# Graph network of four layers: some gathered rows picked by one-hot products on TensorE instead of GpSimd's indirect DMAs

## The edit

In the 24 loop bodies of layers 0, 2 and 3 the first 3, 4 and 2 of the 32 steps of the body two ahead are no longer gathered by GpSimd. For each such step TensorE spreads the 128 source numbers over all partitions in PSUM, VectorE compares them with the 25 x 128 node numbers into 25 one-hot blocks in bfloat16, and TensorE multiplies each block with the layer's table, which is cut beforehand into three bfloat16 parts lying side by side (3 x 129, 3 x 128 or 3 x 136 columns), summing 25 products in one PSUM bank. VectorE adds the three parts into the ring's place. The source numbers come by DMA, from rows that the prologue now writes to HBM. To make room, layer 3's table moves to another buffer, some PSUM places move, and the cut of the table is worked at the start of each of the three layers.

```diff
+PICKS = {0: 3, 1: 0, 2: 4, 3: 2}
...
+            PN = PICKS[L]
+            PICK_HANDS = HANDS // PN if PN else 0
...
+            def landed(i, q, h):
+                made = PN if h == 0 else 0
+                return (i - q) * (8 * (HAND - made)) + 16 * HAND
...
-                            for j in range(HAND):
+                            for j in range(PN if h == 0 else 0, HAND):
...
+                    def pick_hots_of(i, q, k):
+                        dve.wait_ge(pick_row, i * PN + (k + 1))
+                        dve.wait_ge(picked, i * PN + (k - 1 + 2))
+                        row = spread_src.unsqueeze(1).broadcast_to([P, NB, P])
+                        dve.tensor_tensor(pick_hots[(q * PN + k) % 2], row, node_no[:].unsqueeze(2).broadcast_to([P, NB, P]), ALU.is_equal).then_inc(pick_hot, 1)
+
+                    def keep_pick(i, q, k):
+                        dve.wait_ge(picked, i * PN + (k + 1 + 2))
...
+                        got = ps[:, pick_banks[(q * PN + k) % 2], 0:3 * width].rearrange("p (j w) -> p w j", j=3)
+                        dve.tensor_reduce(ring[q][:, k, 0:width], got, AX.X, ALU.add).then_inc(pick_kept, 1)
...
                     def body(i, q, last):
                         for h in range(HANDS):
+                            if PN and not isinstance(i, int) and h % PICK_HANDS == 0 and h // PICK_HANDS < PN:
+                                pick_hots_of(i, q, h // PICK_HANDS)
...
                                 dve.tensor_tensor(a, a, ps[:, (h % DEPTH) * GPH + g, 0:W], ALU.add).then_inc(flushed, 1)
+                            if PN and not isinstance(i, int) and h % PICK_HANDS == 1 and h // PICK_HANDS < PN:
+                                keep_pick(i, q, h // PICK_HANDS)
...
+                    def spread_row(i, q, k):
...
+                        pe.wait_ge(pick_hot, i * PN + (k + 1))
+                        pe.matmul(spread_src, ones[0:1, :], pick_src[q][0:1, k * P:(k + 1) * P], start=True, stop=True).then_inc(pick_row, 1)
+
+                    def pick(i, q, k):
...
+                        pe.wait_ge(pick_hot, i * PN + (k + 2))
+                        pe.wait_ge(pick_kept, i * PN + (k + 1 + 2 * PN - len(set(pick_banks))))
+                        for b in range(NB):
+                            mm = pe.matmul(ps[:, pick_banks[(q * PN + k) % 2], 0:3 * width], pick_hots[(q * PN + k) % 2][:, b, :],
+                                           triple[:, b, :, :].rearrange("p j w -> p (j w)"), start=(b == 0), stop=(b == NB - 1))
+                        mm.then_inc(picked, 1)
+
                     def body(i, q, last):
                         for h in range(HANDS):
+                            picks = PN and not isinstance(i, int) and h % PICK_HANDS == 0 and h // PICK_HANDS < PN
+                            if picks:
+                                spread_row(i, q, h // PICK_HANDS)
                             pe.wait_ge(hot_ready, i * HANDS + h + 1)
...
                             mm.then_inc(multiplied, 1)
+                            if picks:
+                                pick(i, q, h // PICK_HANDS)
                             if h in stages[L] and not last:
                                 stages[L][h](i + 1, 1 - q)
```

More of the change, by code:

```diff
@@ L94, in build_gnn @@
         dst_rows = dram("dst_rows", (STEPS, P), BF16)
+        src_rows = dram("src_rows", (STEPS, P))
         hot_rows = dram("hot_rows", (STEPS // (BODY // 2) * P, BODY // 2 * P), BF16)
@@ L116, in build_gnn @@
         minus_p = sb("minus_p", [P, 1])
+        node_no = sb("node_no", [P, NB])
         ident = sb("ident", [P, P])
@@ L158, in build_gnn @@
         hW = tab[:, :, 0:D]
+        tab3 = A3[:, STEPS * KW - NB * RW:].rearrange("p (b w) -> p b w", w=RW)
         dve_chain = ctx.enter_context(nc.semaphore("dve_chain"))
@@ L303, in row_pass, with turned_scores @@
             acc = A1[:, 0:NB * W].rearrange("p (b w) -> p b w", w=W)
+            PN = PICKS[L]
+            PICK_HANDS = HANDS // PN if PN else 0
+            if PN:
+                src_in = [sem(f"L{L}_src_in{q}") for q in range(2)]
+                part_cut, part_left = sem(f"L{L}_part_cut"), sem(f"L{L}_part_left")
+                pick_hot, picked, pick_kept = sem(f"L{L}_pick_hot"), sem(f"L{L}_picked"), sem(f"L{L}_pick_kept")
+                pick_row = sem(f"L{L}_pick_row")
+                rest = hs[:] if L == 2 else tab3 if L == 3 else tab[:, :, 0:width]
+                chunks = ((0, 15), (15, NB)) if L == 0 else ((0, NB),)
+                cuts = 3 * len(chunks)
+                triple = A1[:, 3400:3400 + -(-NB * width * 3 // 2)].bitcast(BF16)[:, 0:NB * width * 3].rearrange("p (b j w) -> p b j w", j=3, w=width)
+                pick_src = [a_edge[:].rearrange("p c h -> p (c h)")[0:1, q * PN * P:(q + 1) * PN * P] for q in range(2)]
+                pick_home = {0: hs[:].rearrange("p b f -> p (b f)"), 2: A3[:, 3328:3328 + NP], 3: A3[:, 0:NP]}[L]
+                pick_hots = [pick_home[:, j * NP // 2:(j + 1) * NP // 2].bitcast(BF16).rearrange("p (b e) -> p b e", e=P) for j in range(2)]
+                pick_banks = (4, 5) if L == 2 else (4, 4)
+                spread_src = ps[:, 7 if L == 0 else 6, 0:P]
+            def landed(i, q, h):
+                made = PN if h == 0 else 0
+                return (i - q) * (8 * (HAND - made)) + 16 * HAND
+            spread_tops = ps[:, 6, 256:288] if L == 0 else ps[:, 7, 0:32]
+            def turned_scores(k):
+                return ps[0:BODY, 5, P:2 * P] if L == 0 else ps[0:BODY, 4, k * P:(k + 1) * P]
             LEAD = 2 if L == 1 else 1
@@ L358, in _, with load_src @@
                 def _(sp):
-                    if L == 2:
+                    def load_src(i, q):
+                        first = i * BODY
+                        rows = src_rows[first:first + PN, :] if isinstance(first, int) else src_rows[bass.ds(first, PN), :]
+                        sp.dma_start(pick_src[q], rows.rearrange("s e -> (s e)").unsqueeze(0)).then_inc(src_in[q], 16)
+                    if PN:
+                        for q in range(2):
+                            load_src(2 + q, q)
+                    if L == 2:
+                        if PN:
+                            with sp.Fori(0, BODIES // 2 - 2) as u:
+                                for q in range(2):
+                                    sp.wait_ge(pick_row, (u * 2 + q + 1) * PN)
+                                    load_src(u * 2 + q + 4, q)
+                            for q in range(2):
+                                sp.wait_ge(src_in[q], 16 * (BODIES // 2 - 1))
                         return
@@ L394, in _, with serve @@
                             sp.dma_start(borders[:, q, :, :].rearrange("s a e -> s (a e)"), runs[q * BODY:(q + 1) * BODY, :]).then_inc(borders_in[q], 16)
-                    with sp.Fori(0, BODIES // 2 - 1) as u:
-                        for q in range(2):
[L397 to L402, removed]
+                    def serve(i, q, more):
+                        if L < 2:
+                            sp.wait_ge(given, i * TURNS + 4)
+                            load(i + 2, q)
+                        if L == 0:
+                            store_hots(i)
+                        reload_dst(i + 1 if L == 3 else i)
+                        if PN and more:
+                            sp.wait_ge(pick_row, (i + 1) * PN)
+                            load_src(i + 4, q)
+                    if L == 3:
+                        reload_dst(0)
+                    with sp.Fori(0, BODIES // 2 - 2) as u:
+                        for q in range(2):
+                            serve(u * 2 + q, q, True)
+                    for q in range(2):
+                        serve(BODIES - 4 + q, q, False)
                     if L == 0:
                         store_hots(BODIES - 2)
-                    reload_dst(BODIES - 2)
+                    if L < 3:
+                        reload_dst(BODIES - 2)
                     if L == 0:
@@ L422, in _ @@
                         act.sem_inc(extras_ready, 2 * HANDS)
+                    if PN and L:
+                        for j in range(3):
+                            if j:
+                                act.wait_ge(part_left, j)
+                            act.copy(triple[:, :, j, :], rest).then_inc(part_cut, 1)
                     def weigh_edges(i, q):
@@ L473, in body @@
                             for h in range(HANDS):
-                                act.wait_ge(rows_of[q][h], (i + 2 - q) * (8 * HAND))
+                                act.wait_ge(rows_of[q][h], landed(i, q, h))
                                 act.sem_inc(act_turns, 1)
@@ L527, in _ @@
                         dve.sem_inc(dve_rows, 2 * HANDS)
+                    if PN:
+                        dve.sem_inc(pick_kept, 2 * PN)
+                    if PN and L:
+                        for j in range(2):
+                            dve.wait_ge(part_cut, j + 1)
```

(79 more changed lines are left out.)

## What the kernel has to compute

```python
h = jnp.maximum(_layernorm(x, axis=-1), 0.0)
# layer 0: softmax over the edges of each destination, one head
score = leaky_relu(h0 @ attn)[src]
ex = jnp.exp(score - segment_max(score, dst)[dst])
h_new = segment_sum(h0[src] * (ex / segment_sum(ex, dst)[dst])[:, None], dst)
# layer 1: the same with three heads, scores of source, destination and edge
# layer 2: the sum of normed rows (the products with W[k] come after the sum)
agg = segment_sum(h[src] * norm, dst)
# layer 3: eight heads, one maximum over all edges
msg = p[src] * (e / segment_sum(e, tgt)[tgt])[:, :, None]
out = segment_sum(msg, tgt)
```

## Where the time went without the edit

| | |
|---|---|
| median of 3 runs | 4778.98 us (4775.54 to 4786.4) |
| profiled execution | 4772.16 us, span 4770.4 us |
| TensorE matmuls busy | 2446.3 us, 51% |
| VectorE busy | 2215.0 us, 46% |
| ScalarE busy | 1460.8 us, 31% |
| GpSimd busy | 3213.6 us, 67% |
| mean granted TensorE clock | 0.608 |

### One profiled run, no edit

One profiled execution on the slowest core, in us unless ns is written; L12 is line 12 of the kernel. 1 busy time (PEld: TensorE's weight loads), 2 busy tenths in 40 slices (PEclk: granted clock), 3 DMA queues, 4 the chain that ended last, 5 costly groups with the idle time before them and its releaser, 6 DMA issues. The chain is left out here.

```text
span 4770.4 us, 65864 instructions
## 1 busy us (share of the span) xinstructions
PE 2446.3 (51%) x10228; PEld 1834.5 (38%) x10229; DVE 2215.0 (46%) x8954; ACT 1460.8 (31%) x4384; POOL 3213.6 (67%) x3356
## 2 busy tenths in 40 slices
PE   6444444444267777777734444444454445444443
PEld 6334343434133344343433333333332344444443
DVE  3333333334556666666773222222234445555555
ACT  1344444445066666666620000000013111111111
POOL 4577777775377777777317777777742777777773
PEclk6555555555578888888865555555567555555555
DMA  6333333334223333333212212221121333333332
GB/s 137 101 107 108 108 107 108 107 101 88 64 73 81 82 81 81 82 81 81 35 28 53 53 53 53 53 53 53 53 31 54 83 82 82 82 81 82 82 82 40
DMA packets 170811, 362.98 MB, mean 76 GB/s; under 512 B 61226, under 2 KB 88050, under 8 KB 170110
## 3 DMA queue, kind: packets, MB, share of 16 engines
q0 software_dynamic: 107392, 225.56, 21.3%
q1 hardware_dynamic: 63101, 134.62, 8.8%
HBM read 321.25 MB, written 39.49 MB: 76 GB/s over the span
## 5 line engine op out<-in xcount | busy, mean ns | idle before, releaser
L349 POOL DMA_INDIRECT gath<-table,idx_ring x1536 | 1469.6, 957 | 489.3 <-issue 424.9
L349 POOL DMA_INDIRECT A<-table,idx_ring x1536 | 1475.4, 961 | 468.0 <-issue 429.3
L829 PE MATMUL ps<-weighted,onehot 128*128 128x133 f32 (+2 forms) x4160 | 1156.4, 450 | 352.9 <-DVE onehot L546 181.5
L727 DVE TENSOR_TENSOR A<-A,ps 128x133 f32 (+3 forms) x1664 | 595.2, 358 | 1413.9 <-PE ps L829 796.6
L829 PEld LDWEIGHTS ps<-weighted,onehot 128*128 128x128 f32 x4160 | 896.3, 295 | 537.5 <-issue 354.0
L546 DVE TENSOR_SCALAR onehot<-iota_row,dst_step 128x128 f32<-128x128 f32 x2932 | 653.6, 292 | 82.8 <-issue 74.4
L495 ACT COPY weighted<-weights 128x20 f32<-128x20 f32 (+2 forms) x520 | 108.7, 211 | 1145.0 <-PE ps L829 1133.5
L249 POOL DMA_INDIRECT gath<-table,idx_step x128 | 124.4, 972 | 463.7 <-DMA table<-hs 168.2
L829 PE MATMUL ps<-gath,onehot 128*128 128x128 f32 x832 | 211.7, 436 | 332.6 <-DMA gath<-table,idx_ring 268.5
L829 PE MATMUL ps<-A,onehot 128*128 128x128 f32 x832 | 212.9, 438 | 314.2 <-DMA A<-table,idx_ring 290.6
L485 ACT COPY idx_ring<-idx_step 128x32 int32 (+1 forms) x104 | 22.6, 218 | 1056.8 <-DMA A<-table,idx_ring 485.3
(11 more groups left out here) (379 smaller groups left out, 3092.0 us busy)
## 6 DMA issues: line engine op xcount, KB each, us to landing
A<-hot_rows SPq DMA_DIRECT2D x52, 512.0 KB, 3.6
dst_hi<-hot_rows SPq DMA_DIRECT2D x52, 512.0 KB
gath<-table,idx_ring POOLq DMA_INDIRECT x1536
A<-table,idx_ring POOLq DMA_INDIRECT x1536
A<-dst_rows SPq DMA_DIRECT2D x26, 512.0 KB, 5.7
dst_hi<-dst_rows SPq DMA_DIRECT2D x26, 512.0 KB
hot_rows<-A SPq DMA_DIRECT2D x26, 512.0 KB
hot_rows<-dst_hi SPq DMA_DIRECT2D x26, 512.0 KB, 3.0
```

Source lines behind the costliest of these rows:

```text
L349: pool.indirect_dma_start(ring[q][:, s, 0:width], None, table, bass.IndirectOffsetOnAxis(ap=idx_ring[:, q, s:s + 1], axis=0)).then_inc(row ...
L727: dve.tensor_tensor(a, a, ps[:, (h % DEPTH) * GPH + g, 0:W], ALU.add).then_inc(flushed, 1)
L829: mm = pe.matmul(ps[:, (h % DEPTH) * GPH + j // GROUP, 0:W], hots[s], rhs, start=(j % GROUP == 0), stop=(j % GROUP == GROUP - 1))
```

## Forecast, written ahead of the run

The prediction took the serial VectorE-TensorE pick path to bound layer 2, past GpSimd's 40 us a body. Layer 2 +200, layer 0 +80, layer 3 0, with some 20 for cutting tables, made about 300 us more: 5060 us, range 4680 to 5320.

## On the chip

New time over old: 1.1347, so slower.

The changed kernel takes 5424.84 us (median of 4 runs, 5415.83 to 5428.91) where the kernel before took 4782.69 us beside it: a ratio of 1.1347, 95% interval 1.133 to 1.1365, or 642 us more. (A pick is the replacement of one gather step: compare, 25 products, sum of the three parts. A turn is the time from one pick's compare to the next one's.) The span of the profiled execution grew from 4770.4 to 5423.3 us.

What follows compares the result with a forecast made beforehand.

Steps and rivals of the forecast that it cites:

- The limit passes from GpSimd to this path: Layers 0, 2, 3: GpSimd sets the pace at 40 us a body before; afterwards layer 2's serial VectorE-TensorE path needs 47 or more.
- the 268 us to be saved: GpSimd in layers 0, 2, 3: 216 gathers fewer at 1.24 us each, saved if GpSimd stays the limit.
- The 20 us put down for cutting the tables: Cutting the tables for layers 0, 2 and 3 was forecast to add some 20 us.
- the 559.1 us of waiting in layer 2: Layer 2 before the change: waits for GpSimd, spread over 26 bodies as 21.5 us of each 40.
- 300 us on top of 4779: Whole kernel: forecast loss of about 300 us, from layer 2 +200, layer 0 +80, layer 3 0 and some 20 for cutting.
- a turn of 11.7 us at the full clock and 17 at half: Layer 2: two hands with a pick, summed at full clock as 3.4 + 5 + 1 + 1.2 + 0.6 + 0.5.
- The forecast of +200 us: Layer 2's loss over 24 bodies, with four two-hand stretches a body and a clock between half and full.
- the 7 to 16 stated: Layer 2: us lost per body, by the clock, 24 times, from 47 us or more against 40.
- The price of the product, a quarter of a float32 one: TensorE's bfloat16 products of 384 columns: 0.2 us at full clock, 0.38 at half, so 5 to 9 us for 25.
- The compare was forecast at 3.4 us: VectorE's compare over 3200 elements, extended from 287 ns for 128 and 681 ns for 512.
- the step that failed: Bodies: layer 0 27 + 3 x 5 to 6, about 43 to 45 us; layer 3 30 + 2 x 5, about 40.
- The strongest way to the other side: Compares and products overlap, the clock stays high, GpSimd remains the limit: about 4560 us; faster was given 0.27.

## Review

### Why the prediction was right in its direction and too low in its size

- **The main cause.** A pick, which replaces one gather, is a path that goes to and fro between VectorE and TensorE in program order, compare, 25 products, the next hand, its adds, the reduce, the next compare, and nothing of it overlaps the next pick. In layer 2 a turn takes 13.0 us, and a body with its loop overhead 53.6 where GpSimd had needed 40. With the order alone changed in layer 2, so that three of four compares need not follow the products of the pick before, the kernel took 5029.71 us instead of 5424.84, and layer 2's gathers 851.7 us instead of 1230.6. That is shown for layer 2. For layers 0 and 3 it is read from the traces and from the run with fewer picks; their order was not changed by itself.
- **The limit passes from GpSimd to this path.** This step held: GpSimd was the limit before, and saved gathers pay until a body on VectorE and TensorE is longer than on GpSimd. With 1, 2 and 1 picks in place of 3, 4 and 2 the kernel took 4672.1 us against 4774.98, 103 us less for 96 gathers fewer, of the 120 us that 1.25 us each would give. With 3, 4 and 2 the 268 us to be saved were lost again and 642 more. The 20 us put down for cutting the tables held as well: the way from the last hand of one layer to the first of the next grew by some 21 us ahead of layers 2 and 3, and by nothing in a kernel without picks. Two small slips in the forecast bear on nothing else: the 559.1 us of waiting in layer 2 belong to 24 bodies and not 26, which makes 23.3 us a body instead of 21.5, and 300 us on top of 4779 are 5079 and not 5060.
- **Layer 2: a turn of 11.7 us at the full clock and 17 at half, something between to be expected.** Right in its terms: 13.0 us. The forecast of +200 us was low all the same, as the loop lost 272: with four turns of 13.0 and the loop's overhead a body lost 13.6 us, inside the 7 to 16 stated, and the sum had used some 8. The price of the product, a quarter of a float32 one, was an assumption without a row, and somewhat dear: 25 took 4.23 us at the full clock where 5 had been put, and 6.7 mixed. The compare was forecast at 3.4 us and took 3.48. The Trainium skill's VectorE: DVE Perf Modes, in its section on the TRN2 errata, gives (N + 151)/0.96 ns for a float32 `tensor_tensor` add, measured there at 512 and 2048 elements; carried over to this comparison of 3200 elements that is an estimate of 3.49 us, and this trace agrees.
- **Layers 0 and 3: the step that failed.** The forecast took their bodies without the waits for gathers, 27 and 30 us, and added 5 to 6 us for each pick, which gave +80 us for layer 0 and 0 for layer 3. Their loops lost 227 and 111 us, 258 more than forecast, and that is most of the 365 us by which 5060 was too low. The bodies came out at 49.5 and 46.1 us, so by the same sum a pick added 7.5 us in layer 0 and 8 in layer 3. The 5 is what a turn at the full clock, 11.7 us, adds to two hands of 27/8 us each, while for layer 2 a clock between the two had been taken. The clock granted in these loops was 0.71 and 0.65, and the 25 products took 6.7 us on average in both layers (worked out from the start of the first to the end of the last), 1.7 more than the 5 us counted. The rest is smaller: in layer 0 a turn with one of the small stages of the next body took 14.4 us where layer 2's took 13.0. What makes up the rest in layer 3 stays open, and no run changed these two layers alone.

VectorE and TensorE in one turn of layer 0 in the changed kernel, and the waits of its loop (187 to 1385 us): total us, times, longest.

```profile
710.60 6.93 PE L935 MATMUL ps<-A,hs 128*128 128x387 bf16 x25 [4.14 <-DVE hs L605]
717.37 0.27 PE L883 MATMUL ps<-ident,topped 128*32 128x128 f32 x1
717.68 0.41 DVE L674 TENSOR_TENSOR_SCAN run_all<-borders_all,ps 32x128 f32<-32x128 f32 x1 [5.79 <-PE ps L883]
```

```profile
PE ps L935 <- DVE hs L605: 318.5, 72, 13.7
...
DVE run_all L674 <- PE ps L883: 137.1, 24, 5.8
DVE row_col L693 <- PE ps L894: 129.7, 24, 5.5
```

At two of the three picks of a body VectorE thus waits 5.7 and 5.4 us on average for a stage that stands behind the products on TensorE. That is not a cost on top of the turn: it takes the place of the 5.7 us that VectorE waits in layer 2 for the hand behind the products.

- **The clock.** TensorE idles 4.28 us during each compare and begins the products at half pace, one each 0.32 us for about 16 of them, then 0.17. Kept busy by 22 idle products ahead of each pick in layer 2, it did the 25 in 4.23 us, and the time fell by 209 us; but layer 2 stayed 72 us longer than before the change, so the clock is a part of the cause and the order the rest. With the old order and these faster products layer 2's gathers took 1031.2 us, with the new order alone 851.7, although its products were no faster (4.23 to 7.0 us): these 180 us are the order's. The Trainium skill's TensorE: Matmul & The Clock Gate, under HAM oscillation, describes bursts of products that begin at half clock again after each wait for a DMA, and advises to arrange the loop so that the engine stays busy. The traces agree, for a wait for VectorE: 6.68 us behind it and 4.23 without it.
- **The strongest way to the other side** was that compares and products overlap and the clock stays high. In the changed kernel they did not; with the new order in layer 2 they did, the clock rose from 0.75 to 0.88, and that layer became 107 us shorter than before.

### What to carry to other kernels

When work is moved off a saturated engine, price the path that takes it over in program order, from one result to the next of its kind, and not by the busy shares of the engines: here two engines at 48% and 67% were the limit. Ask whether the producer of item k+1 is issued before the consumer of item k; moving one small instruction ahead of a long burst, and the compares that wait for it one hand forward, gave back 395 us. Where the order stays serial, take only as many items as fit below the old limit.

### What was not expected of the hardware

Extra work made the kernel faster: 22 products whose results nobody reads, ahead of every pick in layer 2, took 209 us off the time, since they filled the 4 us in which TensorE waited and the 25 products behind them then took 4.23 us instead of 6.68. And a bfloat16 product of 384 columns with a new weight matrix took 0.17 us at the full clock, 25 in 4.23 us. The weight loads between them, some 0.10 us each in that run, were therefore hidden for the most part beside the products.
